# Expert tiles ranked and filled from both ends, weight fetches on a first-tile vote, and outputs accumulated in place

### Which function is being tuned?

```python
def attn_a(x, w_qkv, w_o):            # one head; x is (8, 2048, 1024)
    q, k, v = split(einsum('bsd,fd->bsf', x, w_qkv))
    attention = softmax(einsum('bhqd,bhkd->bhqk', q, k) * SCALE, axis=1)   # axis 1 is the head axis, size 1
    values = einsum('bhqk,bhkd->bhqd', attention, v)
    return values @ w_o.T
def ffn(x, Wg, W1, b1, W2, b2):       # 8 experts, top 2, 1024 -> 2048 -> 1024
    probs = softmax(x @ Wg)
    topk_p, topk_i = top_k(probs, 2)
    # for each token and each of its two experts e:
    #   out[token] += p * (relu(x @ W1[e] + b1[e]) @ W2[e] + b2[e])
x = x + attn_a(layernorm(x), w_qkv, w_o)
x = x + ffn(layernorm(x), Wg, W1, b1, W2, b2)
x = x + attn_b(layernorm(x), ...)     # q, k, v with convolution, delta rule, moving average, gate, Wo
x = x + ffn(layernorm(x), Wg, W1, b1, W2, b2)
```

### What was edited?

Experts are ranked by their number of tokens (equal counts by number). Ranks 0, 2, 4, 6 fill tiles from 0 upwards, ranks 1, 3, 5, 7 from 38 downwards, unused tiles lie between. Stream A takes tiles upwards, stream B downwards; the first four tiles in time are A's, then the streams alternate, and the last three are B's. The two most voted experts of the first 128 tokens (`gidx`) set what is fetched before the routing is known; once it is known, the first tile of each stream fetches again unless the guess equals its expert. `y_d`, `x1_d` and `x2_d` are gone: the first block's result is stored in `out`, and both feed-forward stages accumulate there. In block b the additions of the planes are gone, the gate's normalization takes its square root on ScalarE instead of an iteration on VectorE, and the gate's transposes and matmuls come one iteration later, so that there are 23 iterations instead of 22. Three of the five VectorE multiplications that build `sB` move to GpSimd.

```diff
+        lead = [0] * LEAD + [1, 0] * (NA - LEAD) + [1] * (NTI - NA - (NA - LEAD))     # LEAD = 4
         def stream(k):
-            return 0 if k == 0 or k % 2 == 1 else 1
+            return lead[k]
...
         def tile_of(k):
-            return nth(k) + NA * stream(k)
+            return nth(k) if stream(k) == 0 else NTI - 1 - nth(k)
...
-            pool.dma_start(out=w1p[0][0], in_=w1f_d[0][0:128, :]).then_inc(S["pfA"], 16)
-            pool.dma_start(out=w1p[0][1], in_=w1f_d[1][0:128, :]).then_inc(S["pfA"], 16)
-            pool.dma_start(out=w2p[0][0], in_=w2f_d[0][0:128, :]).then_inc(S["pfA"], 16)
-            pool.wait_ge(S["us1"], NT)
-            pool.dma_start(out=w2p[0][1], in_=w2f_d[1][0:128, :]).then_inc(S["pfA"], 16)
+            def early(s, layer, piece):
+                pool.indirect_dma_start(
+                    out=(w1p if layer == 1 else w2p)[s][piece], out_offset=None,
+                    in_=(w1f_d if layer == 1 else w2f_d)[piece],
+                    in_offset=IndirectOffsetOnAxis(ap=gidx[:, s:s + 1], axis=0),
+                    bounds_check=bc_w, oob_is_err=False).then_inc(S["pfA" if s == 0 else "pfB"], 16)
...
-            for t in POOL_T:
+            for n, t in enumerate(POOL_T):
+                if n == 4:
+                    pool.wait_ge(S["vtx"], 1)
+                    for layer in (1, 2):
+                        for piece in range(2):
+                            early(0, layer, piece)
...
+            pool.wait_ge(S["xn2"], 4)
+            pool.wait_ge(S["x1s0"], 64)
+            early(1, 1, 0)
...
                 def scatter(k):
-                    if g == 0:
-                        pool.indirect_dma_start(out=y_d, out_offset=off, in_=ysb[k % NY], in_offset=None,
-                                                bounds_check=bc_y, oob_is_err=False).then_inc(S[f"ys{k % NY}"], 16)
-                    else:
-                        if k > 0:
-                            pool.wait_ge(S[f"ys{(k - 1) % NY}"], 16 * ring(NY, k - 1, g))
-                        pool.indirect_dma_start(out=out, out_offset=off, in_=ysb[k % NY], in_offset=None,
-                                                compute_op=ALU.add).then_inc(S[f"ys{k % NY}"], 16)
+                    if k > 0:
+                        pool.wait_ge(S[f"ys{(k - 1) % NY}"], 16 * ring(NY, k - 1, g))
+                    pool.indirect_dma_start(out=out, out_offset=IndirectOffsetOnAxis(ap=yidx[:, j:j + 1], axis=0),
+                                            in_=ysb[k % NY], in_offset=None,
+                                            compute_op=ALU.add).then_inc(S[f"ys{k % NY}"], 16)
...
+                if g == 1:
+                    early(1, 1, 0)
+                    early(1, 1, 1)
+                pool.wait_ge(S["rse"], g + 1)
+                spread(2, pc1)
+                spread(3, pc2)
+                spread(4, pc3)
                 pool.wait_ge(S["rte"], g + 1)
-                pool.wait_ge(S["pfA" if g == 0 else "pf2"], 64)
-                for k in range(NB):
-                    bias(k)
+                bias(0)
+                pool.wait_ge(S["pfA"], 64 * (g + 1))
                 for piece in range(2):
                     weights(0, 1, piece)
                     weights(0, 2, piece)
-                weights(2, 1, 0)
...
                 for k in range(NX):
                     tokens(k)
-                weights(2, 1, 1)
-                weights(2, 2, 0)
-                weights(2, 2, 1)
+                if g == 0:
...
+                    early(1, 1, 1)
+                early(1, 2, 0)
+                early(1, 2, 1)
                 for k in range(NTI + 1):
...
+                        if k == LEAD - 1:
+                            pool.wait_ge(S["pfB"], 64 * (g + 1))
+                            for piece in range(2):
+                                weights(LEAD, 1, piece)
+                                weights(LEAD, 2, piece)
...
+            # elect: key = 8 * votes - number; the two largest keys are the guesses
+                v.scalar_tensor_tensor(vkey[:, :], bank[:, 0:8], 8.0, io8, ALU.mult, ALU.subtract)
...
-            def combine(u):
-                pool.wait_ge(S["cld"], 16 * (u + 1))
-                pool.wait_ge(S["cy0"], 16 * (u + 1))
-                pool.wait_ge(S["cy1"], 16 * (u + 1))
-                pool.tensor_tensor(rtile[:, :], rtile[:, :], ND[:, :], ALU.add).then_inc(S["csx"], 1)
-                pool.wait_ge(S["csx"], u + 1)
-                pool.tensor_tensor(rtile[:, :], rtile[:, :], DP[:, :], ALU.add).then_inc(S["cx2"], 1)
```

More of the change, by code:

```diff
@@ L30 @@
 NB = 4
-GC = 895
+GC = 915
+LEAD = 4
+NP = 13
 RND = 12582912.0
-SEED = 1597463007.0
-POOL_T = (3, 7, 11, 15)
+POOL_T = (3, 5, 7, 9, 11, 13, 15)
 class Tick:
@@ L96, in build_nc @@
         lgs = sbuf("lgs", (128, 128), F32)
-        convw_s = sbuf("convw_s", (128, 96), F32)
+        vmask = sbuf("vmask", (128, 8), BF16)
+        vlg, vkey, veq, vmx = [sbuf(f"v{i}", (128, 8), F32) for i in range(4)]
+        guess = sbuf("guess", (128, 2), F32)
+        gidx = sbuf("gidx", (128, 2), U32)
+        convw_s = sbuf("convw_s", (128, 104), F32)
         diag = sbuf("diag", (128, 96 * 128), BF16)
@@ L123, in build_nc @@
         gmx, gsm, gi, pr1, pr2 = [sb(f"gs{i}", (128, NT), F32) for i in range(5)]
-        tls, inc8, exo = [sb(f"ge{i}", (128, 8), F32) for i in range(3)]
-        tcj = sb("tcj", (128, NTI * 8), F32)
+        tls, key, par, exo, efl, eup, rnk = [sb(f"ge{i}", (128, 8), F32) for i in range(7)]
+        cmp, sam = [sb(f"gm{i}", (128, 64), F32) for i in range(2)]
+        tcj, tck = [sb(f"gj{i}", (128, NTI * 8), F32) for i in range(2)]
         te, tsame, wb, wf = [sb(f"gt{i}", (128, 40), F32) for i in range(4)]
@@ L145, in build_nc @@
         zer = mix[:, 17 * D:19 * D].bitcast(F32)
+        xq = [mix[:, (i if i < 5 else i + 4) * D:(i + 1 if i < 5 else i + 5) * D] for i in range(NP)]
         xn1 = [wA[:, (29 + i) * D:(30 + i) * D] for i in range(3)]
@@ L182, in build_nc @@
         S_b = [sb(f"S_b{h}", (128, 512), BF16) for h in range(NH)]
-        ND = sb("ND", (128, D), F32)
-        DP = sb("DP", (128, D), F32)
+        N_s, D_s, Dt, P2 = [sb(f"nd{i}", (128, 512), F32) for i in range(4)]
         Nt = sb("Nt", (128, 512), F32)
@@ L259, in build_nc @@
                  ((2, 2), (2, 3), (0, 0), (0, 1), (0, 2), (0, 3)))
-        ITERS = range(-2, 20)
+        ITERS = range(-2, 21)
         def stage(i):
             ok = lambda t: t if 0 <= t < NT else None
-            return ok(i + 2), ok(i), ok(i - 2), ok(i - 3), ok(i - 4)
+            return ok(i + 2), ok(i), ok(i - 2), ok(i - 3), ok(i - 4), ok(i - 5)
         TU, U7 = {}, {}
         for i in ITERS:
-            tl, fb, tp, ts, tg = stage(i)
-            for kind, t in (("k", tp), ("q", tp), ("v", tp), ("h", tg), ("l", tg), ("x", tl), ("o", ts)):
+            tl, fb, tp, ts, tg, tz = stage(i)
+            for kind, t in (("k", tp), ("q", tp), ("v", tp), ("h", tz), ("l", tz), ("x", tl), ("o", ts)):
                 if t is not None:
@@ L419, in _ @@
                     u = t - 1
-                    pe.wait_ge(S[f"gev{u % 2}"], u // 2 + 1)
+                    pe.wait_ge(S["gev"], u + 1)
+                    if u == 0:
+                        for c in range(8):
+                            pe.matmul(pb[4][:, 8:16], xT[0][:, c * 128:(c + 1) * 128],
+                                      wg_s[:, c * NE:(c + 1) * NE], start=(c == 0), stop=(c == 7))
                     for c in range(8):
@@ L775, in _ @@
             for i in ITERS:
-                tl, fb, tp, ts, tg = stage(i)
+                tl, fb, tp, ts, tg, tz = stage(i)
+                if i == 17:
+                    count(1, pb[0])
                 for s in range(15):
@@ L984, in _ @@
                         cscan(s, ts)
[L985 to L988, removed]
+                    if tz is not None:
+                        gate(s, tz)
+                    if s == 8 and i < 20:
+                        roots(tl, tp, ts, tg)
                     if fb is not None:
@@ L996, in _ @@
                                        scale=csd[:, 0:1]).then_inc(S["cxl"], 1)
+                    if s == 10 and tg is not None:
+                        tail(tg)
                     if s == 14 and tl is not None and tl % 2 == 1:
@@ L1076, in _ @@
                 moments(2 * p, "mo2")
-                if p > 0:
-                    evac(2 * p - 2)
                 scaling(2 * p, "sd2", "rs2")
-            evac(NT - 2)
+                if p == 1:
+                    v.wait_ge(S["glm"], 1)
+                    vote(pb[4][:, 8:16])
+                if p == 3:
+                    v.wait_ge(S["ldo"], 16)
+                    v.wait_ge(S["ldcv"], 16)
+                    elect(0, pb[4])
             def ffn(g):
@@ L1087, in ffn @@
                     v.wait_ge(S["oz"], 16)
+                    for b in range(4):
+                        v.wait_ge(S[f"xns{b}"], 16 if b < 3 else 16 * (NT - 3))
                 else:
@@ L1445, in gate, with tail @@
```

(47 more changed lines are left out.)

356 lines of the change are left out of this document (186 added, 170 removed).

### What did one profiled run look like?

One profiled execution on the slowest core, in us unless ns is written; L12 is line 12 of the kernel. 1 busy time (PEld: TensorE's weight loads), 2 busy tenths in 40 slices (PEclk: granted clock), 3 DMA queues, 4 the chain that ended last, 5 costly groups with the idle time before them and its releaser, 6 DMA issues.

```text
span 2606.9 us, 54312 instructions; the slowest of 8 cores (2429.2 to 2606.9 us)
## 1 busy us (share of the span) xinstructions
PE 2022.3 (78%) x20704; PEld 1555.7 (60%) x20704; DVE 917.1 (35%) x2404; ACT 701.4 (27%) x1719; POOL 903.8 (35%) x1023
## 2 busy tenths in 40 slices
PE   1221699999997838999999999874029999999687
PEld 1121467776765527887887788762027677767454
DVE  4560122222221133655655665553302222222111
ACT  3220111211111124555554554432002112212111
POOL 0121244444442224334334333320304545454232
PEclk9555799999998969999999999985559999999798
DMA  9959411111197752222222110052683333336993
GB/s 221 217 139 178 88 51 54 58 51 55 50 176 129 127 146 67 70 73 76 66 70 75 63 61 30 26 126 72 104 179 51 51 54 52 58 55 96 176 212 47
DMA packets 100828, 244.28 MB, mean 94 GB/s; under 512 B 52512, under 2 KB 53712, under 8 KB 94944
## 3 DMA queue, kind: packets, MB, share of 16 engines
q0 software_dynamic: 76656, 163.37, 33.9%
q1 hardware_dynamic: 23920, 77.44, 8.6%
HBM read 1431.99 MB, written 74.97 MB: 578 GB/s over the span
## 4 chain that ended last, share of the span: by engine, by line
PE 62%; DMA 16%; DVE 10%; issue 5%; another core or an unknown queue 4%; ACT 2%; POOL 1%; DVEq 0%; SPq 0%; POOLq 0%; ACTq 0%
PE pb L460 19%; PE pb L483 19%; PE pb L520 5%; PE pb L723 4%; DMA wA<-w1f,ix 4%; DMA out<-mix,ix 3%; DMA wA<-w2f,ix 3%; PE pbt L703 2%; PE pb L738 2%; PE pb L474 1%; DMA mix<-woT 1%; DMA xn_d<-mix 1%; PE pb L634 1%; PE pbt L443 1%
## 5 line engine op out<-in xcount | busy, mean ns | idle before, releaser
L460 PE MATMUL pb<-mix,wA 128*128 128x128 bf16 x5120 | 319.9, 228 | 102.2 <-DMA wA<-w1f,ix 96.4
L460 PEld LDWEIGHTS pb<-mix,wA 128*128 128x128 bf16 x5120 | 313.5, 103 | 114.9 <-issue 105.3
L1251 DVE TENSOR_SCALAR mix<-pb,b1c 128x128 bf16<-128x128 f32 x624 | 175.8, 345 | 525.4 <-PE pb L460 518.4
L851 ACT ACTIVATE mix<-pb,b1c 128x128 bf16<-128x128 f32 x624 | 178.4, 368 | 599.8 <-PE pb L460 545.5
L483 PE MATMUL pb<-wA,mix 128*128 128x512 bf16 x1280 | 286.9, 382 | 10.3 <-DMA wA<-w2f,ix 10.3
L460 PEld LDWEIGHTS pb<-mix,wB 128*128 128x128 bf16 x4864 | 275.3, 98 | 13.7 <-issue 2.7
L460 PE MATMUL pb<-mix,wB 128*128 128x128 bf16 x4864 | 281.2, 219 | 1.9 <-issue 1.8
L483 PE MATMUL pb<-wB,mix 128*128 128x512 bf16 x1216 | 270.7, 381 | 2.9 <-DMA wB<-w2f,ix 2.9
L1236 DVE TENSOR_SCALAR mix<-pb,gy 128x512 f32<-128x512 f32 x78 | 58.6, 751 | 516.3 <-PE pb L483 516.3
L839 ACT ACTIVATE mix<-pb,gy 128x512 f32<-128x512 f32 x78 | 53.7, 688 | 692.0 <-PE pb L483 692.0
L483 PEld LDWEIGHTS pb<-wA,mix 128*128 128x128 bf16 x1280 | 122.6, 98 | 172.0 <-issue 33.0
(11 more groups left out here) (294 smaller groups left out, 3139.9 us busy)
## 6 DMA issues: line engine op xcount, KB each, us to landing
wB<-x SPq DMA_DIRECT2D x8, 1024.0 KB, 19.5
wA<-w1f POOLq DMA_DIRECT2D x4, 2048.0 KB, 37.4
wA<-w2f POOLq DMA_DIRECT2D x4, 2048.0 KB, 55.8
x_d<-wB SPq DMA_DIRECT2D x16, 512.0 KB, 6.0
Crtile<-x_d SPq DMA_DIRECT2D x16, 512.0 KB, 3.3
CND<-y_d SPq DMA_DIRECT2D x16, 512.0 KB, 3.9
CDP<-y_d SPq DMA_DIRECT2D x16, 512.0 KB, 4.9
x_d<-Crtile SPq DMA_DIRECT2D x16, 512.0 KB, 3.6
```

Source lines behind the costliest of these rows:

```text
L460: i = pe.matmul(pb[q][:, cc * 128:(cc + 1) * 128], w1[:, o:o + 128], xT[k % 2][:, c * 128:(c + 1) * 128], start=(c == 0), stop=(c == 7))
L851: i = act.activation(hT[k % 2][:, m * 128:(m + 1) * 128], pb[q][:, cc * 128:(cc + 1) * 128], AF.Relu, bias=b1c[k % NB][:, m:m + 1])
L1251: i = v.tensor_scalar(hT[k % 2][:, m * 128:(m + 1) * 128], pb[q][:, cc * 128:(cc + 1) * 128], b1c[k % NB][:, m:m + 1], 0.0, ALU.add, ALU.max)
```

### What were the times without the change?

| | us |
|---|---|
| time, median of 3 runs (2594.22 to 2597.07) | 2594.23 |
| profiled execution, its own time | 2608.43 |
| its span, core 3, the slowest | 2606.9 |
| spans of the 8 cores | 2429.2 to 2606.9 |
| TensorE busy, core 3 | 2022.3 (78%) |
| VectorE, GpSimd, ScalarE busy, core 3 | 917.1, 903.8, 701.4 |

### What was expected?

The slowest core, core 3, was taken to set the time through weights fetched after the routing. From 2594 us: less 170 for waits, less 12 for block b's start, plus 25 for some core's loss, about 2437; range 2385 to 2500.

### Did it help?

New time over old: 0.9869, so faster.

The changed kernel takes 2560.94 us (median, 2558.72 to 2570.47) where the kernel before takes 2594.22; the ratio is 0.9869, 95% interval 0.9852 to 0.9886. It is faster by 33 us, 1.3%, and 157 were forecast.

A forecast was written before the change was run, and what follows sets the result against it.

The forecast's parts named there:

- Tokens alike, few experts, a vote that is mostly right: Routing: a core's tokens are nearly alike after normalization and choose few experts, so a vote should mostly guess the two right.
- 8 MB less lie behind each routing: Weight fetches of both feed-forward stages: with two experts guessed by vote, 8 MB less must come after each routing.
- 170 us of two waits off core 3: Core 3's waits for tokens behind weights (116.7 us) and stream A's first-layer weights (96.4): about 170 of 213.1 us go.
- which brings it to core 7's level: Core 3, 177.7 us longer than core 7 before, comes to core 7's level by losing about 170 us of waits.
- the late switch: Expert tiles: a large expert no longer straddles the two streams, so the late switch goes too; no separate size given.
- Some core will lose 20 to 40 us again: Some core of eight has a nearly equal leading pair misordered or a third expert overflowing stream A: 20 to 40 us.
- Block b starts without the planes, 10 to 15 us: Start of block b: it begins without the planes, estimated to save 10 to 15 us.
- a third expert in stream A: On some core a third expert overflows stream A, one of two cases forecast to cost 20 to 40 us.

### Why was the prediction wrong?

The changed kernel gained 33 us where 157 were forecast. The main cause lies in the first feed-forward stage: the voted weights are fetched in the middle of the stores of the normalized tokens, the routing waits for these stores and begins 34 to 43 us later on every core, and on core 0 two changes of expert then fall within three tiles, 49 us over the usual. With the voted fetch issued after the stores and the lead of stream A cut from four tiles to two, core 0 took 2465.3 us against 2554.8 in the profiled executions on one chip.

**Tokens alike, few experts, a vote that is mostly right: right.** Every token gets the same large sum of values, so a core uses two to five experts, and the two experts guessed from its first 128 tokens were the right ones, in the right order, in 15 of the 16 cases that the reference's router gives. The exception is core 7 in the second stage, where expert 2 has 2048 tokens and expert 0 has 2044, the first tile votes 128 to 128, and the lower number goes first. There the two wrong fetches cost about 60 us: block b's end to first tile took 127.3 us and the stage 605.2, on core 6, guessed right, 101.5 and 570.7. The prediction had put 20 to 40 us on such a core.

**"8 MB less lie behind each routing": right in the second stage, paid for in the first.** In the second stage the way from block b to the first tile got 40.6 us shorter on core 3 and 49.7 on core 0. In the first stage, the prediction did not ask where the voted 8 MB would go. Before, expert 0's were fetched at a fixed address while the input was being summed; a vote can only be had after the first tile, and so the fetch was issued at 107.5 us, into the stores of the first block's results, and one store was held in issue for 36.27 us. This is the main cause of the small gain on an ordinary core, and it is shown: with the voted fetch issued after the stores the first tile's first layer began at 201 to 205 us instead of 237 to 243 on all eight cores, and with only the wait moved behind the routing at 216 to 221. Core 7 shows the price by itself: it has 2048 tokens each for experts 0 and 2, so that its weights for stream A were the right ones before and after, and its first tile still came 46.2 us later (296.0 against 249.8 us).

**170 us of two waits off core 3, "which brings it to core 7's level": the step that failed.** Of the two waits, for tokens behind weights and for the first-layer weights of stream A (213.1 us), 130.8 went. Others grew in their place. TensorE's waits on core 3 over the whole run, first the kernel before, then the changed one:

```profile
PE pb L433 <- DVE mix L1198: 42.0, 2, 21.2
PE pb L428 <- DVE gmask L1125: 25.8, 2, 15.9
```

```profile
PE pb L426 <- DVE gmask L1153: 80.2, 2, 63.0
PE pb L459 <- DMA wA<-w1f,ix: 68.1, 4, 37.4
PE pb L432 <- POOL mix L1622: 57.9, 2, 29.0
PE pb L459 <- DMA wB<-w1f,ix: 31.7, 3, 10.8
PE pbt L442 <- DMA mix<-xn_d,ix: 14.2, 2, 7.2
```

The wait for the router's mask rose by 54.4 us, and 31.7 us for stream B's first layer are new. Core 3 got 109 us faster and not 170. To the first tile it gained nothing, 294.1 us before and 296.4 after, because the late routing took back what the right guess gave; with the voted fetch after the stores it took 256.7. From there to block b it gained 16.6 us (661.2 and 644.6), for the late switch did not go: a third expert with 11 tokens still follows in stream A and costs two gaps, 18.1 and 23.1 us where 15.14 are usual. And core 7's level was none to reach: it rested on expert 0, loaded in advance and right on that core, and core 7 itself went from 2429.2 to 2528.3 us.

**The routing itself got longer, which the prediction did not count.** The wait of 29.0 us in each stage, 21.2 before, is for the matrices that sort the pairs. In the second stage on core 0 VectorE works 14.2 us from the counting matmuls to the first of them, 8.4 before, since the experts are ranked there, and the multiplications moved to GpSimd end 14.8 us later, where VectorE's five took 12.7. That is 8 us a stage on the way to the first tile; it was not tried alone.

**"Some core will lose 20 to 40 us again": far too small.** Core 0 got 106.5 us slower up to the last tile of the first stage, nearly as much as it gained behind it (109.1), and became the slowest core at 2560.2 us. Of this 36.3 lie ahead of the first tile, where the routing came late. About 49 are two experts that change within three tiles, one in each stream: gaps of 31.7, 33.9 and 28.7 us where 15.14 are usual. Two more gaps at the end of the stage hold 42.5 over the usual, and 21.6 us of gaps that core 0 had in the kernel before are gone. The prediction named a third expert in stream A, but not that both streams can change at once. Writing the results without accumulation left two of the three gaps; between 11.9 and 20.8 of their 47.9 us over the usual on that chip went, so that the accumulation, whose scatters each wait for the one before, has a share in them. With the lead of stream A cut from four tiles to two, which puts seven tiles between the changes, and the fetch issued after the stores, the same gaps held 15.1 us. In that run one execution took 2477.61 us against 2556.34 for the changed kernel on the same chip, 79 of the 119 to 124 us between the forecast and the measured times. Core 0 gained 89.5: 37.2 ahead of the first tile, 33 at the changes of expert, 5 net at the end of the stage, 18 in the second stage, less 4 ahead of that stage. It rests on one execution for the whole kernel, and on three for core 0 (2460.5 to 2465.9 us, against 2549.8 to 2581.7 in nine of the changed kernel). What the other 40 us are was not tried; the core that was then slowest, at 2476.1 us, is core 7 with its wrong guess.

**The end of the first stage, not forecast.** Three B tiles now stand last, and their skipped fetches queue behind block b's weights: two gaps of 23 to 30 us on cores 1 to 7. They looked like a loss and are nearly none. With block b's weights issued last the gaps vanished, and block b's projections began 14 us later on core 4 all the same; with a lead of two they vanished too, and block b began 5 us earlier. What block b waits for there is the last accumulating scatter, which stands behind the same 8 MB.

**"Block b starts without the planes, 10 to 15 us": it came inside the block, and larger.** The way from the last tile to block b's first projection got 23.7 us shorter on core 3 and 24.1 on core 0, but that is the time of the two gaps at the end, spent earlier: with a lead of two, where core 3 has no such gaps, the way took 64 us, against 62.4 before. Block b itself got 20.4 and 28.0 us shorter. TensorE's waits there, core 3 between 1100 and 1600 us, first the kernel before, then the changed one:

```profile
PE pb L556 <- DVE CND L1302: 10.3, 10, 1.3
PE pb L520 <- DVE CDP L1313: 8.9, 10, 0.9
PE pbt L679 <- DVE CS_f L1368: 7.0, 10, 1.0
```

```profile
PE pbt L678 <- DVE CS_f L1429: 9.9, 10, 1.2
```

Waits of 10.3 and 8.9 us in ten iterations are gone; they were for VectorE's work on tiles that shared a buffer with the planes. Whether the missing planes or the gate's shorter chain on VectorE freed them was not tried.

### What carries over to other kernels?

When a fetch becomes dependent on data, ask first when it can be issued at the earliest and which stores it will meet there: here a right guess fetched in a busy stretch (296.4 us to core 3's first tile) was no better than a wrong one fetched in an idle stretch (294.1), and the price shows at whoever waits for the stores. When the slowest of several cores sets the time, work out the schedule for each core's own data, above all for the core with the most changes of weights; the one that was slowest before says little on the one that will be. And a gap in front of a limit that stays (here 8 MB of weights for the next block, with the last scatter behind them) is no gain to be had: follow it to the first instruction behind that limit.

### What did the runs show of the hardware that was not expected?

- A fetch that is skipped by its index still waits its turn. In the changed kernel TensorE stood 37.1 us for the first-layer weights of stream A's second tile on core 0, which are skipped since the expert is the same; ahead of them in GpSimd's queue lay 6 MB for stream B. At the end of the stage, where skipped fetches stood behind 8 MB for block b, two gaps of 23 to 30 us went when these 8 MB were issued last.
- In some profiled executions of the edited kernels, two neighbouring cores (0 and 1, once 4 and 5) ran the first stage's steady tiles at 15.7 to 15.9 us instead of 15.14, at a granted clock of 1.00 on cores 0 and 1 and of 0.98 and 0.99 on cores 4 and 5. TensorE's waits on core 0 between 320 and 650 us, with the late fetch alone:

```profile
PE pb L459 <- issue: 9.5, 20, 0.5
PE pb L482 <- issue: 3.3, 21, 0.2
```

The changed kernel has no such wait in that stretch, and the same program text for the tiles. Some 20 to 30 us in 39 tiles hang on it, an estimate from the 0.5 to 0.8 us per tile; what it is was not found.
- Stores on one queue and a fetch on another did not share evenly in time: a single 512 KB store stood 36.27 us in issue beside 10 MB of fetches, while the stores before it took 0.40 and 2.71.
